# The second half of a mixing layer moved among the edge sums, with raw token rows normalised per expert block

### What does this kernel compute?

```python
xn = layernorm(x)                                   # rows of 256
g  = relu(concat([xn, segment_sum(w[:, None] * xn[dst], src, 3125)]) @ W + b)
m  = mix(xn)
x  = x + g + m
# inside mix, for each row o of the attention output (512 channels)
r  = logmap0(proj(expmap0(o)))                      # a gain per row, from the norm of o
ft = r @ w_res.T + b_res                            # 256 channels
fx = proj(expmap0(ft))                              # tanh of the norm of ft, over the norm
# mixture of experts
xt     = layernorm(x)
logits = xt @ Wr + br                               # 8 per row; the best two, softmax gates
z      = layernorm(xt)                              # a second normalisation of the rows
y_e    = gelu((z * ln_g[e] + ln_b[e]) @ W1[e] + b1[e]) @ W2[e] + b2[e]
out    = x + gate1 * y_e1 + gate2 * y_e2
```

### What does the change do?

- The 32 blocks that were kept for after the segments are spread over the segments, of which there are now 30. Mixing's second half runs inside them, in groups of five tiles: the gain of the row norms in segment 7, 12, ..., bias, square sums, root and tanh in segment 8, 13, ..., and the additions to X in segment 9, 14, ....
- The router's matmul is 96 columns wide (the 8 columns of Wr repeated 12 times) where it was 8 wide; the next tile's product overwrites the superfluous columns.
- X isn't normalised in place. Raw rows are stored to z_d during the logits, from ScalarE's queue; scale and bias of each row are stored beside its gates. VectorE normalises each expert block's fetched rows. The rows for `out` are stored by SyncE's queue, behind the weights, and the first addition to `out` waits for them.
- W1 and W2 are laid out in DRAM so that a partition's part of an expert is contiguous (8 KB each, where they were rows of 4 KB and 1 KB).

```diff
-GT = 32
-SEG = NT + 3
+SEG = NT + 5
+GU = 5
...
-    return G1 + (EB - GT - G1) * seg // SEG
+    return G1 + (EB - G1) * seg // SEG
...
-                sp.dma_start(W2[:, e, :, :], io["W2"][e].rearrange("(k p) c -> p k c", p=128)).then_inc(w2_in, 16)
-
-            sp.wait_ge(ft_ready, 1)
+                sp.dma_start(W2[:, e, :, :], io["W2"][e]).then_inc(w2_in, 16)
...
             sp.wait_ge(mixed, 1)
             sp.wait_ge(g_mm, EB)
             for e in range(NE):
-                sp.dma_start(W1[:, e, :, :], io["W1"][e].rearrange("(k p) h -> p k h", p=128)).then_inc(w1_in, 16)
+                sp.dma_start(W1[:, e, :, :], io["W1"][e]).then_inc(w1_in, 16)
             load_w2(7)
             sp.wait_ge(n_x, 8)
             load_w2(3)
-
-            z_t = io["z_d"].rearrange("(t p) c -> p t c", p=T)
-            for u in (0, 3, 1, 4, 2):
-                t = 5 * u
-                if t < ZA:
-                    sp.wait_ge(z_put, t + 5)
-                else:
-                    sp.wait_ge(z_put2, t + 5 - ZA)
-                sp.dma_start(z_t[0:112, t:t + 5, 0:C], X[0:112, t:t + 5, :]).then_inc(z_out, 16)
-                sp.dma_start(z_t[112:T, t:t + 5, 0:C], X[112:T, t:t + 5, :]).then_inc(z_out, 16)
-            sp.wait_ge(g_ready, 1)
-            sp.dma_start(z_t[0:112, :, C:ZW], gates[0:112, :, :]).then_inc(g_out, 16)
-            sp.dma_start(z_t[112:T, :, C:ZW], gates[112:T, :, :]).then_inc(g_out, 16)
             sp.wait_ge(n_x, NT)
             for e in range(4, 7):
                 load_w2(e)
+            out_t = io["out"][0:N, :].rearrange("(t p) c -> p t c", p=T)
+            for u in range(5):
+                t = 5 * u
+                sp.dma_start(out_t[0:112, t:t + 5, :], X[0:112, t:t + 5, :]).then_inc(base_out, 16)
+                sp.dma_start(out_t[112:T, t:t + 5, :], X[112:T, t:t + 5, :]).then_inc(base_out, 16)
 
...
-            pool.wait_ge(z_tr, NT)
-            pool.wait_ge(zb_ready, 1)
-            pool.wait_ge(base_out, 32 * (NT // 5))
-            for t in range(ZA, NT):
-                P.tensor_scalar(X[0:T, t, :], X[0:T, t, :], rz[:, t:t + 1], zbias[:, t:t + 1], ALU.mult, ALU.add).then_inc(z_put2, 1)
...
+                if b == 0:
+                    pool.wait_ge(base_out, 32 * (NT // 5))
...
             def logits(t):
                 pe.wait_ge(z_T, t + 1)
                 for k in range(2):
-                    mm = nc.tensor.matmul(ps[0:T, 7, NE * t:NE * t + NE], zT[t % 2][:, k, :], Wr[:, k, :], start=(k == 0), stop=(k == 1))
+                    mm = nc.tensor.matmul(ps[0:T, 7, NE * t:NE * (t + WIDE)], zT[t % 2][:, k, :],
+                                          Wr[:, k, :].unsqueeze(1).to_broadcast([128, WIDE, NE]), start=(k == 0), stop=(k == 1))
                 mm.then_inc(z_lg, 1)
...
             def ex_x(b, s, r):
-                pe.wait_ge(xs_in[s], 16 * (r + 1))
+                need(pe, m_xn, b + 1)
...
+            def five(u):
+                return slice(GU * u, GU * u + GU)
+
+            def row_norms(u):
+                act.wait_ge(a_sq, GU * u + GU)
+                nc.scalar.activation(tmpa[:, five(u)], o2[:, five(u)], ACT.Sqrt).then_inc(o_root, 1)
+
+            def final_square(t):
+                act.wait_ge(ft_ready, t + 1)
+                need(act, f2_ready, t)
+                nc.scalar.activation(junk.rearrange("p (q c) -> p q c", q=4), HC[0:T, 0:4, T * t:T * t + C // 4], ACT.Square,
+                                     accum_out=f2[:, t:t + 1]).then_inc(f2_ready, 1)
+
+            def final_norms(u):
+                act.wait_ge(f2_ready, GU * u + GU)
+                nc.scalar.activation(tmpa[:, five(u)], f2[:, five(u)], ACT.Sqrt).then_inc(f_root, 1)
+
+            def final_tanh(u):
+                act.wait_ge(f_clip, u + 1)
+                nc.scalar.activation(tmpb[:, five(u)], tmpa[:, five(u)], ACT.Tanh).then_inc(f_tanh, 1)
+
             for s in range(SEG):
                 lo, hi = mark(s), mark(s + 1)
                 cut4 = [lo + (hi - lo) * q // 4 for q in range(5)]
+                if s >= GU + 2 and s % GU == 2:
+                    row_norms(s // GU - 1)
                 if 1 <= s < NT + 1:
                     denominators(s - 1)
                 for b in range(cut4[0], cut4[1]):
                     select(b + AH)
                 if s < NT:
                     rows_out(s)
+                if s >= GU + 3 and s % GU == 3:
+                    for t in range(s - 8, s - 5):
+                        final_square(t)
                 for b in range(cut4[1], cut4[2]):
                     select(b + AH)
                 if s < NT:
                     sums_out(s)
+                if s >= GU + 3 and s % GU == 3:
+                    for t in range(s - 5, s - 3):
+                        final_square(t)
+                    final_norms(s // GU - 1)
                 for b in range(cut4[2], cut4[3]):
                     select(b + AH)
                 if 2 <= s < NT + 2:
                     mix_copy(s - 2)
                 for b in range(cut4[3], cut4[4]):
                     select(b + AH)
-                if s >= 3:
+                if 3 <= s < NT + 3:
                     mix_store(s - 3)
-
-            act.wait_ge(a_sq, NT)
-            nc.scalar.activation(tmpa, o2, ACT.Sqrt).then_inc(row_out, 1)
-            for t in range(NT):
-                if t % 2 == 1:
-                    select(EB - GT + t // 2 + AH)
-                act.wait_ge(ft_ready, t + 1)
-                need(act, f2_ready, t - 1)
-                nc.scalar.activation(junk[t % 2].rearrange("p (q c) -> p q c", q=4), HC[0:T, 0:4, T * t:T * t + C // 4], ACT.Square,
-                                     accum_out=f2[:, t:t + 1]).then_inc(f2_ready, 1)
-            act.wait_ge(f2_ready, NT)
-            nc.scalar.activation(tmpa, f2, ACT.Sqrt).then_inc(row_out, 1)
-            act.wait_ge(row_in, 5)
-            nc.scalar.activation(tmpb, tmpa, ACT.Tanh).then_inc(row_out, 1)
-            for b in range(EB - GT + NT // 2 + AH, EB):
-                select(b)
...
+            z_t = io["z_d"].rearrange("(t p) c -> p t c", p=T)
             for t in range(NT):
                 act.wait_ge(z_tr, t + 1)
                 need(act, z_lg, t - 1)
                 nc.scalar.activation(zT[t % 2], ps[:, t % 2, 0:256].rearrange("p (k n) -> p k n", k=2)[:, :, 0:T], ACT.Copy).then_inc(z_T, 1)
                 if t % 5 == 4:
-                    act.dma_start(out_t[0:112, t - 4:t + 1, :], X[0:112, t - 4:t + 1, :]).then_inc(base_out, 16)
-                    act.dma_start(out_t[112:T, t - 4:t + 1, :], X[112:T, t - 4:t + 1, :]).then_inc(base_out, 16)
+                    act.dma_start(z_t[0:112, t - 4:t + 1, 0:C], X[0:112, t - 4:t + 1, :]).then_inc(z_out, 16)
+                    act.dma_start(z_t[112:T, t - 4:t + 1, 0:C], X[112:T, t - 4:t + 1, :]).then_inc(z_out, 16)
                 if t == 18:
+                    act.wait_ge(row_in, 5)
+                    nc.scalar.activation(tmpb, tmpa, ACT.Sqrt).then_inc(row_out, 1)
+                if t == 20:
                     act.wait_ge(row_in, 6)
                     nc.scalar.activation(tmpb, tmpa, ACT.Sqrt).then_inc(row_out, 1)
-                if t == 20:
-                    act.wait_ge(row_in, 7)
-                    nc.scalar.activation(tmpb, tmpa, ACT.Sqrt).then_inc(row_out, 1)
-            act.wait_ge(zb_ready, 1)
-            act.wait_ge(base_out, 32 * (NT // 5))
-            for t in range(ZA):
-                nc.scalar.activation(X[0:T, t, :], X[0:T, t, :], ACT.Identity, bias=zbias[:, t:t + 1],
-                                     scale=rz[:, t:t + 1]).then_inc(z_put, 1)
-            act.wait_ge(row_in, 8)
+            act.wait_ge(row_in, 7)
             nc.scalar.activation(e21, e21, ACT.Exp).then_inc(row_out, 1)
 
             for g in range(len(LA) - 1):
                 n = LA[g + 1] - LA[g]
                 act.wait_ge(l_hot, g + 1)
                 nc.scalar.activation(owner[g % 2][:, 0:n, 1, :, :], owner[g % 2][:, 0:n, 0, :, :], ACT.Copy, scale=pone[0:T, :]).then_inc(l_own, 1)
+                if g == 0:
+                    act.wait_ge(g_ready, 1)
+                    act.dma_start(z_t[0:112, :, C:ZW], gates[0:112, :, :]).then_inc(g_out, 16)
+                    act.dma_start(z_t[112:T, :, C:ZW], gates[112:T, :, :]).then_inc(g_out, 16)
...
+            def row_gains(u):
+                g = five(u)
+                v.wait_ge(v_eps, GU * u + GU)
+                chain(V.reciprocal(cc_[:, g], epsc[:, g]))
+                chain(V.tensor_scalar(cc_[:, g], cc_[:, g], ATT_EPS, None, ALU.mult))
+                chain(V.tensor_tensor(cc_[:, g], cc_[:, g], cc_[:, g], ALU.mult))
+                v.wait_ge(o_root, u + 1)
+                chain(V.tensor_tensor(tmpa[:, g], tmpa[:, g], cc_[:, g], ALU.mult))
+                chain(V.tensor_scalar(tmpa[:, g], tmpa[:, g], MIN_NORM, None, ALU.max))
+                chain(V.reciprocal(tmpa[:, g], tmpa[:, g]))
```

(170 more changed lines are left out.)

4 lines of the change are left out of this document (2 added, 2 removed).

### Where does the old version spend its time?

How to read it: one execution, slowest core, us unless ns; L and a number is a source line. 1 busy time by engine, 2 the same in 40 slices (tenths; PEclk the granted TensorE clock), 3 DMA queues, 4 the chain that set the end, 5 groups by cost and what they waited for, 6 DMA issues and landing times.

```text
span 1373.3 us, 20166 instructions
## 1 busy us (share of the span) xinstructions
PE 1065.8 (78%) x5500; PEld 859.3 (63%) x5501; DVE 722.1 (53%) x1612; ACT 601.0 (44%) x1549; POOL 682.1 (50%) x657
## 2 busy tenths in 40 slices
PE   2599678975666667666676656929999999999996
PEld 1377544443545556555555433818999999999995
DVE  9988535554566666666666648773232323232320
ACT  0244224447656556656565536342333333333332
POOL 3568665666665666656665663031333333323231
PEclk8799879996888788888888885558999999999998
DMA  6021122332332223322232348981212222222221
GB/s 152 15 78 38 49 82 84 92 89 88 91 88 83 85 82 88 88 77 85 85 92 80 90 87 142 343 255 32 40 31 39 31 37 33 35 35 35 35 35 20
DMA packets 65708, 108.04 MB, mean 79 GB/s; under 512 B 16717, under 2 KB 47346, under 8 KB 65634
## 3 DMA queue, kind: packets, MB, share of 16 engines
q0 software_dynamic: 33792, 73.27, 23.1%
q1 hardware_dynamic: 28182, 30.14, 7.2%
q10 hardware_dynamic: 3660, 3.80, 0.9%
HBM read 88.77 MB, written 18.37 MB: 78 GB/s over the span
## 4 chain that ended last, share of the span: by engine, by line
PE 51%; DVE 14%; issue 14%; another core or an unknown queue 7%; POOL 5%; DVEq 4%; ACT 3%; DMA 2%; ACTq 0%; POOLq 0%
PE ps L733 15%; PE ps L744 15%; PE ps L604 9%; DVE arena_c L1194 6%; POOL rec_d L493 5%; PE ps L651 4%; DVEq L1182 2%; PE ps L613 2%; PE ps L682 1%; DVEq L1180 1%; PE ps L723 1%; PE ps L567 1%; ACT arena_e L825 1%; PE ps L689 1%
## 5 line engine op out<-in xcount | busy, mean ns | idle before, releaser
L503 POOL DMA_INDIRECT arena_c<-y_d,arena_e x440 | 426.8, 970 | 254.4 <-issue 105.5
L604 PE MATMUL ps<-arena_c,arena_e 128*125 128x256 f32 x880 | 289.4, 462 | 205.9 <-DVE arena_c L1194 164.0
L604 PEld LDWEIGHTS ps<-arena_c,arena_e 128*125 128x125 f32 x880 | 182.9, 226 | 291.2 <-issue 265.7
L1194 DVE TENSOR_TENSOR arena_c<-arena_c,ps 125x256 f32 x440 | 182.9, 416 | 212.8 <-remote 96.2
L825 ACT ACTIVATE arena_e<-arena_e 128x125 f32<-128x125 bf16 x440 | 204.8, 509 | 148.8 <-PE ps L604 93.7
L527 POOL DMA_INDIRECT out<-arena_a,bn x56 | 88.8, 1586 | 281.4 <-ACT arena_a L969 278.5
L744 PE MATMUL ps<-arena_c,arena_d 128*128 x896 | 208.4, 386 | 0.0
L958 ACT ACTIVATE arena_d<-ps,small 128x128 f32<-128x128 f32 x448 | 121.6, 382 | 184.2 <-PE ps L733 184.2
L744 PEld LDWEIGHTS ps<-arena_c,arena_d 128*128 128x128 f32 x896 | 165.6, 190 | 27.0
L1474 DVE TENSOR_SCALAR arena_a<-ps,small 128x128 f32<-128x128 f32 x112 | 40.8, 405 | 213.3 <-PE ps L723 213.3
L733 PEld LDWEIGHTS ps<-arena_a,arena_d 128*128 128x128 f32 x896 | 106.3, 195 | 2.6 <-DVE arena_a L1474 1.2
(11 more groups left out here) (317 smaller groups left out, 1317.9 us busy)
## 6 DMA issues: line engine op xcount, KB each, us to landing
arena_c<-in_W SPq DMA_DIRECT2D x8, 1024.0 KB
arena_a<-in_W SPq DMA_DIRECT2D x8, 1024.0 KB, 14.1
arena_c<-y_d,arena_e POOLq DMA_INDIRECT x440
x<-in_x SPq DMA_DIRECT2D x5, 560.0 KB
out<-x ACTq DMA_DIRECT2D x5, 560.0 KB
z_d<-x SPq DMA_DIRECT2D x5, 560.0 KB
y_d<-arena_c SPq DMA_DIRECT2D x15, 125.0 KB
y_d<-arena_a SPq DMA_DIRECT2D x10, 125.0 KB
```

What stands on the lines that cost most here:

```text
L503: pool.indirect_dma_start(ring[:, b % GR, :], None, io["y_d"], bass.IndirectOffsetOnAxis(gix[:, b:b + 1], 0)).then_inc(gth[b % GR], 16)
L604: nc.tensor.matmul(pair(b), sel[b % SR], ring[:, b % GR, :], start=True, stop=True).then_inc(g_mm, 1)
L1194: V.tensor_tensor(part, part, pair(b), ALU.add).then_inc(g_acc, 1)
```

### How fast was the old version?

| | |
|---|---|
| median of 3 runs | 1371.25 us (1364.6 to 1371.79) |
| the profiled execution | 1375.07 us, span 1373.3 us |
| TensorE, matmuls | 1065.8 us busy, 78% |
| VectorE | 722.1 us, 53% |
| ScalarE | 601.0 us, 44% |
| GpSimd | 682.1 us, 50% |
| granted TensorE clock, mean | 0.861 |
| chain that ended last | TensorE 51%, VectorE 14%, issue 14%, GpSimd 5% |

### What happened to the run time?

About level: a run takes 0.27% more time than it did.

The changed kernel takes 1372.38 us (median of 42 runs, 1368.23 to 1377.34) where the kernel before takes 1369.44 us (42 runs, 1362.86 to 1374.01): a ratio of 1.0027, 95% interval 1.0018 to 1.0036. It isn't faster; it is slower by a quarter of a per cent. The profiled execution took 1370.36 us, span 1368.2 us. So the spans of the two traces (1373.3 and 1368.2 us) read 5 us in the change's favour where the clock says 3 us against it, and a stage's difference of a few us between the traces is worth no more than that.

The account below looks back on a forecast made before the run. Beside the gather no engine was taken as full (VectorE 65%, TensorE 71%, GpSimd 63%); the expert stage stays bound by TensorE. Savings of 8 + 4 + 3 = 15 us took 1371 to 1356 us, 8 times in 10 between 1341 and 1370.

Parts of the forecast that it names:

- The 8 us of the spread: Edge sums with mixing: moving 32 gathered blocks and mixing's second half into the segments saves 8 us.
- at most 15 us of the 50 can go: Tail after the segments, 23 + 27 = 50 us: 32 blocks alone need about 35 us, capping the saving at 15.
- 39 busy us: VectorE's work in the 50 us of last blocks and mixing's second half: 19.8 + 19.3 = 39 us.
- The 4 us of the logits: Logits, 30 us at clock 0.56: fuller tail and 96-column matmuls keep the clock up; at most 6.8 us, 4 taken.
- the fuller stretch ahead: Tail before the logits: being fuller, it should help keep the clock up there, part of the 4 us.
- The 3 us of the routing: Routing: ScalarE freed of 7.5 us of normalisation, and weight loads clearing the DMA engines before the first token fetch, save 3 us.
- The way to the other side: Segments and logits: root and tanh stall VectorE 5 us five times, logits at half clock: about 1382 us; slower by over 0.5%: 0.09.
- the expert stage has room for one more VectorE operation a block: Expert stage: stays bound by TensorE, so one added VectorE operation per block fits; no term in the sum.

### Why was the prediction wrong?

The prediction said 1356 us, as the sum of 8 us from spreading the last blocks and mixing's second half, 4 us from the logits and 3 us from the routing. Measured were 1372.38 us beside 1369.44, a ratio of 1.0027 (1.0018 to 1.0036). Ratios are to the kernel before, run in the same session.

**Main cause.** Two things together. The spread, which was to bring half of the gain, brings nothing: put alone into the kernel before, it gave a ratio of 1.0004 (0.9993 to 1.0016). And the stores of the raw rows, issued by ScalarE inside the logits loop, hold that engine for 9.96 and 8.25 us in the profile, behind which transposed tiles and logits wait. With these stores issued by SyncE instead, ahead of the last weight loads, the ratio fell from 1.0027 to 0.9958 (0.9942 to 0.9975), some 9.5 us. The hold cost more than all the rest of the change gained. Without the hold the time would be about 1364 us (0.9958 x 1369.44, an estimate), inside the predicted range of 1341 to 1370 but still short of a gain of 0.5%.

**The 8 us of the spread: mis-sized, measured 0.** The step that failed is "Thirty-two blocks alone need about 35 us if the gather sets their pace, so at most 15 us of the 50 can go". It went by the 997 ns that GpSimd is busy for one gather (31.9 us for 32), and not by the time after which the rows are there. The stretch of 51.3 us (812 to 863.3 us before) held 36 blocks, and GpSimd's timeline of the changed kernel shows how fast it can issue gathers. Start, length, and idle time ahead in brackets:

```profile
811.25 0.94 POOL L498 DMA_INDIRECT arena_c<-y_d,arena_e  x1 [0.30 <-issue]
812.50 0.94 POOL L498 DMA_INDIRECT arena_c<-y_d,arena_e  x1 [0.30 <-issue]
813.75 0.95 POOL L498 DMA_INDIRECT arena_c<-y_d,arena_e  x1 [0.31 <-issue]
815.00 0.95 POOL L498 DMA_INDIRECT arena_c<-y_d,arena_e  x1 [0.30 <-issue]
818.18 0.94 POOL L498 DMA_INDIRECT arena_c<-y_d,arena_e  x1 [2.23 <-issue]
```

One every 1.25 us at best, not every 1.0. But the rows of the last gathers land more slowly than that. The DMA view of the changed kernel, the gathers' queue q0 (packets, MB, share of the 16 DMA engines' time), from 780 to 800 and from 812 to 820 us:

```profile
q0 software_dynamic: 676, 1.84, 31.6%
q0 software_dynamic: 229, 0.62, 96.4%
```

No weights move in either window, and yet a packet takes 0.54 us of an engine in the second where it takes 0.15 us in the first (0.33 and 0.15 us in the kernel before). A gather is 48 packets. Counted along this queue, gathers land some 2.4 us behind their issue (the median) up to the 416th of 440; from the next on they fall behind, and the last lands over 13 us behind its issue. From the landing of the 417th to that of the 440th pass 47.6 us in the kernel before and 43.3 to 47.1 us in the seven traces with the spread, where only the last five tiles of mixing's second half stand beside them. So these 24 blocks take over 43 us wherever the second half stands, and a few of the 50 us could go, not 15. VectorE was full with the additions to X from 843.4 to 858.1 us before, 15 of its 39 busy us, but by the other traces the last gathered rows wouldn't have been there much sooner without them. The measured worth of the whole move is 0; what the segments lose by it isn't split further.

Why the last gathers are slow wasn't tested. Packing the reference's edges by the kernel's rule fills about 417 blocks, and the kernel always gathers 440, so the slow ones are probably blocks without edges, all of whose slots fetch one and the same row. The test would be to leave them out.

**The 4 us of the logits: the mechanism right, the change's own store left out.** Wide products hold the clock up. In the first 13.1 us of the changed kernel's logits it is 0.87; with narrow products, all else as in the kernel that stores from SyncE, it is 0.52 and the stage takes 30.2 us instead of 24.4. That the fuller stretch ahead would help was wrong: with the spread alone and narrow products the clock of the logits is 0.50. The gain of 5.8 us in the stage is there when nothing holds ScalarE (in the total it isn't clear of noise: ratios of 0.9958 and 0.9974, with overlapping intervals); in the changed kernel the stage takes 42.5 us instead of 30.2. The prediction has no term for the raw rows' stores: it put the issue of a store on ScalarE at nothing, and with it what the neighbouring queue carries.

**Why the store holds its engine.** The kernel before issued stores of the same size from ScalarE in the same loop, and the longest took 2.15 us to issue:

```profile
885.45 2.15 ACTq L933 DMA_DIRECT2D out<-x  x1
```

One part of the change that makes the difference is shown: the weights went from packets of 4 KB and 1 KB to packets of 8 KB. The two queues are served packet for packet (710 of SyncE's queue and 713 of ScalarE's in 14 us), so a 1 KB row waits for an 8 KB one each time, and the stores' queue gets 51 packets per us instead of 84. With the weights in their old rows the holds fell from 18.2 to 7.7 us, the logits from 42.5 to 29.8 us and the ratio to 0.9987 (0.9973 to 1.0002). The other part is argued, not tested: tiles follow each other faster (0.8 us instead of 1.15), so a store of five tiles, 625 rows, comes every 3.8 us instead of every 5.8. By these rates (an estimate) it needs 12.3 us to drain at 51 rows per us and 7.4 us at 84, so the queue backs up soonest in the changed kernel. The Trainium skill, in "DMA: Bandwidth & Descriptors", section "Queues, rings and completion order", says that each DMA engine takes turns between the queues it has work for, at packet granularity. The traces agree with that, with 710 to 713 and, with the weights in old rows, 422 to 419. It adds that a packet is typically 9 to 17 descriptors; the packets of these two queues are single rows here and can't show that. The depth of the queue at which an issue begins to hold its engine wasn't measured by itself.

**The 3 us of the routing: not there.** From the last logits to the first expert matmul the kernel before took 36.2 us. The kernels with stores from SyncE took 38.8 us and, with the gates' stores moved too, 35.7 us. The changed kernel's 31.2 us in its profile is probably the other side of the hold: the weights drained meanwhile (DMA share 0.47 there, 0.92 with the stores moved), and the wait was paid in the logits. ScalarE, freed of 7.5 us of normalisation, got the gates' stores on its queue: the second of them holds it for 2.1 us in the changed kernel's profile and for 9.54 us with the raw rows' stores moved. The first fetch also has to wait for these stores to land.

**The way to the other side** named stalls of VectorE on ScalarE's root and tanh, 5 us for each group of five tiles, and a clock at half speed. Neither came: the waits of VectorE from 347 to 855 us, with the spread alone and in the changed kernel, have none for that root or tanh, and the wide logits ran at 0.77 to 0.86 wherever nothing held ScalarE for long. With the spread alone the 25 segments took 411.3 us instead of 405.2, with eight blocks more in them.

**What was right:** the expert stage has room for one more VectorE operation a block. It takes 443.6 us before and 443.4 us after.

### What carries over to other kernels?

Price a gathered block by the distance between landings, not by the time that GpSimd is busy with one, and count what the stretch really holds: work that runs in its shadow frees little when it is moved. Give a store an issuing engine that nothing waits for; an engine whose copies feed a pipeline loses its time at the issue as soon as the queue backs up. When one queue's rows are made longer, ask what its neighbours move beside it: with turns taken by the packet, packets of 8 KB instead of 4 KB on one side took the other from 84 to 51 packets per us. And before a stage of one trace is explained against a stage of another, see how far traces of the same code differ: here by 11.6 us at the first addition to X.

### What did the runs show of the hardware?

- A transfer's issue on ScalarE's queue isn't a fixed cost: the same store of 65 KB took 0.54, 0.73, 9.96, 8.25 and 1.78 us to issue in one execution. The Trainium skill ("Trainium Kernel Development and Optimization", section "Key Constraints") says that issuing from several engines only saves the sequencer's issue time. Here that time was not small change: beside weight loads from SyncE, two such issues cost ScalarE 18.2 us.
- With both queues full the 16 engines moved 420 GB/s with 8 KB packets beside the 1 KB ones and 415 GB/s with 4 KB ones; the sum hardly changes, the division between the queues does.
- Twelve times the columns in a product that only needs 8 made the stage shorter, from 30.2 to 24.4 us: the clock granted was 0.86 instead of 0.52. In the other traces with wide products it was 0.77 to 0.84 over the stage.
- Indirect gathers of 128 rows of 1 KB were issued every 1.25 us at best. In all eight traces the first 416 of 440 landed 2.4 us behind their issue in the median and the last 24 by up to 12 to 17 us, 1.9 to 2.1 us apart.
